# Cross-attention with layer norm: exact zeros among the scores found by a compare with accumulated minimum in place of a logical AND

### What is the reference?

```python
qh = (q @ Wq.T).reshape(B, S, H, dh).transpose(0, 2, 1, 3)      # B 8, S 256, H 16, dh 16
kh = (k @ Wk.T).reshape(B, S, H, dh).transpose(0, 2, 1, 3)
vh = (v @ Wv.T).reshape(B, S, H, dh).transpose(0, 2, 1, 3)
scores = jnp.einsum('bhqd,bhkd->bhqk', qh, kh) / math.sqrt(dh)
scores = jnp.where(mask_pad == 0, NEG, scores)
scores = jnp.tril(scores)
scores = jnp.where(scores == 0, NEG, scores)                    # also a score that is exactly zero
attw = jax.nn.softmax(scores, axis=-1)
out = jnp.einsum('bhqk,bhkd->bhqd', attw, vh)
out = out.transpose(0, 2, 1, 3).reshape(B, S, E)
out = out @ Wo.T + bo
return layer_norm(out + res, gamma, beta)
```

### What was edited?

`score_nonzero` no longer ANDs the bf16 copy with a running tile. It compares the copy with zero, with the minimum of the results accumulated into one column per step; the compare's own 128x3072 result is not read. At the end one reduction over the 16 columns stands in place of the six matmuls, ScalarE's sum and the compare of the total. Two memsets at the start go away.

```diff
-        all_nonzero = sb("all_nonzero", [P, SW], BF16)
-        one_col, total, count_copy = sb("one_col", [P, 1], BF16), sb("total", [1, 1]), sb("count_copy", [1, 512])
+        nonzero, least = sb("nonzero", [P, SW], BF16), sb("least", [P, M])
...
             pv_late(N - 2, last_O[0])
-            pe.wait_ge(s_ones, 4)
-            pe.wait_ge(s_zero, M)
-            for k in range(SW // 512):
-                last = nc.tensor.matmul(count_ps, one_col[:, :], all_nonzero[:, k * 512:(k + 1) * 512],
-                                        start=(k == 0), stop=(k == SW // 512 - 1))
-            last.then_inc(s_count, 1)
             pe.wait_ge(s_tri_dve, 2)
...
             take_o(N - 1, last_O[1], s_last_o)
-            act.wait_ge(s_count, 1)
-            nc.scalar.activation(count_copy[:, :], count_ps, ACT.Identity, bias=0.0, scale=1.0,
-                                 accum_out=total[:, :]).then_inc(s_total, 1)
...
             def score_nonzero(m):
                 dve.wait_ge(s_max, m + 1)
                 after(dve, s_zero, m)
-                nc.vector.tensor_tensor(all_nonzero[:, :], s_copy[m % 2][:, :], all_nonzero[:, :],
-                                        ALU.logical_and).then_inc(s_zero, 1)
+                nc.vector.tensor_scalar(nonzero[:, :], s_copy[m % 2][:, :], 0.0, None, ALU.not_equal, ALU.min,
+                                        accum_out=least[:, m:m + 1]).then_inc(s_zero, 1)
...
-            nc.vector.memset(all_nonzero[:, :], 1.0).then_inc(s_ones, 1)
-            nc.vector.memset(one_col[:, :], 1.0).then_inc(s_ones, 1)
...
-            dve.wait_ge(s_total, 1)
-            nc.vector.tensor_scalar(ok[0:1, 0:1], total[:, :], float(P * SW), None, ALU.is_ge).then_inc(s_ok, 1)
+            dve.wait_ge(s_zero, M)
+            nc.vector.tensor_reduce(ok[:, 0:1], least[:, :], AX_X, ALU.min).then_inc(s_ok, 1)
```

More of the change, by code:

```diff
@@ L112, in cross_attention_layer_norm_kernel @@
         last_y = [s_ps[:, 0, 0:E], s_ps[:, 1, 0:E]]
-        count_ps = Bk[0:1, :]
         ok_ps = A[:, 0:P]
@@ L304, in cross_attention_layer_norm_kernel @@
         s_ones, s_ok, s_okt, s_allok, s_flag = sems("s_ones", "s_ok", "s_okt", "s_allok", "s_flag")
-        s_warm, s_odd, s_late, s_act_warm, s_last_o, s_upper, s_tri_dve, s_count, s_total = sems(
-            "s_warm", "s_odd", "s_late", "s_act_warm", "s_last_o", "s_upper", "s_tri_dve", "s_count", "s_total")
+        s_warm, s_odd, s_late, s_act_warm, s_last_o, s_upper, s_tri_dve = sems(
+            "s_warm", "s_odd", "s_late", "s_act_warm", "s_last_o", "s_upper", "s_tri_dve")
         s_gamma6, s_beta6 = sems("s_gamma6", "s_beta6")
@@ L868, in check_den @@
                 if b == 0:
-                    dve.wait_ge(s_ones, 4)
+                    dve.wait_ge(s_ones, 2)
                 dve.wait_ge(s_den, (b + 1) * T)
```

### What does the profiler show before the change?

How to read it: one execution, slowest core, us unless ns; L and a number is a source line. 1 busy time by engine, 2 the same in 40 slices (tenths; PEclk the granted TensorE clock), 3 DMA queues, 4 the chain that set the end, 5 groups by cost and what they waited for, 6 DMA issues and landing times.

```text
span 168.0 us, 3270 instructions
## 1 busy us (share of the span) xinstructions
PE 144.2 (86%) x1231; PEld 96.1 (57%) x1231; DVE 121.9 (73%) x187; ACT 91.0 (54%) x123; POOL 82.2 (49%) x128
## 2 busy tenths in 40 slices
PE   7898979995999999999999999999999776587611
PEld 7766646663666666656665666666666454363500
DVE  6166564868465898689968896789678987576593
ACT  1327373757249364957395738682878272374300
POOL 5001408050805054874487458746774707989230
PEclk9999999999699999999999999999999999879985
DMA  4895000500060003202230213010101000010203
GB/s 134 271 245 194 4 0 0 187 4 0 0 187 4 2 2 119 72 0 66 89 100 0 66 54 134 4 62 16 47 4 62 2 4 0 2 62 0 66 0 125
DMA packets 10815, 10.05 MB, mean 60 GB/s; under 512 B 680, under 2 KB 10800, under 8 KB 10800
## 3 DMA queue, kind: packets, MB, share of 16 engines
q1 hardware_dynamic: 9440, 9.05, 17.2%
q10 hardware_dynamic: 1360, 0.79, 1.6%
HBM read 7.74 MB, written 2.10 MB: 59 GB/s over the span
## 4 chain that ended last, share of the span: by engine, by line
PE 66%; DVE 10%; ACT 8%; POOL 7%; issue 7%; DVEq 0%; POOLq 0%; ACTq 0%
PE m_ps L479 18%; PE m_ps L548 9%; PE m_ps L497 8%; PE s_ps L507 8%; PE m_ps L576 5%; PE s_ps L513 4%; PE m_ps L555 4%; ACT prob L745 4%; POOL prob L384 3%; PE s_ps L582 3%; ACT o_sb L752 3%; PE m_ps L568 2%; DVE stats L885 2%; POOL xbo L405 2%; DVE y L880 2%
## 5 line engine op out<-in xcount | busy, mean ns | idle before, releaser
L831 DVE TENSOR_SCALAR_CACHE_REDUCE s_copy<-s_ps 128x3072 bf16<-128x3072 f32 x16 | 53.7, 3354 | 16.8 <-PE s_ps L507 16.8
L384 POOL TENSOR_SCALAR_AFFINE_SELECT prob<-prob 128x512 f32<-128x512 f32 (+1 forms) x47 | 35.5, 784 | 54.3 <-ACT prob L745 54.3
L745 ACT ACTIVATE prob<-s_ps,bias 128x2048 f32<-128x2048 f32 (+1 forms) x32 | 47.5, 1537 | 4.0 <-DVE bias L837 4.0
L507 PE MATMUL s_ps<-qz,kT_b 32*128 32x256 f32 (+1 forms) x192 | 32.6, 492 | 2.2 <-ACT prob L745 1.6
L842 DVE TENSOR_TENSOR all_nonzero<-s_copy,all_nonzero 128x3072 bf16<-128x3072 bf16 x16 | 27.9, 1747 | 0.0
L548 PE MATMUL m_ps<-prob,v 128*32 128x256 f32 x240 | 19.7, 398 | 4.6 <-POOL prob L384 3.2
L507 PEld LDWEIGHTS s_ps<-qz,kT_b 32*128 32x128 f32 x192 | 16.0, 189 | 13.3 <-ACT prob L745 7.6
L513 PE MATMUL s_ps<-qz,kT_b 32*128 32x256 f32 x128 | 23.0, 435 | 0.1
L752 ACT COPY o_sb<-m_ps 128x256 f32<-128x256 f32 x30 | 11.2, 372 | 12.2 <-PE m_ps L555 12.2
L479 PE MATMUL m_ps<-xT_b,wq 128*128 128x256 f32 x64 | 16.3, 395 | 1.3 <-ACT o_sb L752 1.2
L497 PE MATMUL m_ps<-wv,cT_b 128*128 128x256 f32 x64 | 15.9, 392 | 0.4 <-ACT o_sb L752 0.2
(11 more groups left out here) (89 smaller groups left out, 179.3 us busy)
## 6 DMA issues: line engine op xcount, KB each, us to landing
xT_b<-in_xT_dram SPq DMA_DIRECT2D x8, 256.0 KB, 3.5
cT_b<-in_cT_dram SPq DMA_DIRECT2D x8, 256.0 KB, 3.6
x_b<-in_x_dram SPq DMA_DIRECT2D x8, 256.0 KB, 3.0
out_dram<-z SPq DMA_DIRECT2D x6, 256.0 KB, 2.1
wq<-in_WqT_dram ACTq DMA_DIRECT2D x2, 128.0 KB, 4.2
wk<-in_WkT_dram ACTq DMA_DIRECT2D x2, 128.0 KB, 4.5
wv<-in_WvT_dram ACTq DMA_DIRECT2D x1, 256.0 KB, 4.5
wo<-in_WoT_dram SPq DMA_DIRECT2D x1, 256.0 KB, 4.1
```

What stands on the lines that cost most here:

```text
L384: pool.affine_select(out=diag, in_=diag, compare_op=ALU.is_ge, fill=0.0, base=0, pattern=[[0, n] for n in free] + [[1, P]], channel_multip ...
L507: return nc.tensor.matmul(s_ps[:, EARLY_BANK[strip], at:at + (heads.stop - heads.start) * S], kT_b[p][rows, j, 0:P], qz[p][rows, j, heads, ...
L745: nc.scalar.activation(prob[m % 2][:, part], s_ps[:, :, :].rearrange("p a n -> p (a n)")[:, part], ACT.Exp, bias=bias[m % 2][:, :], scale= ...
L831: nc.vector.tensor_scalar(s_copy[m % 2][:, :], s_ps[:, :, :].rearrange("p a n -> p (a n)"), SCALE, None, ALU.mult, ALU.max, accum_out=gmax ...
```

### How long did it take before?

| | before |
|---|---|
| time, median of 3 runs | 169.6 us (169.35 to 170.57) |
| profiled execution, own time | 169.82 us |
| profiled execution, span | 168.0 us |
| TensorE matmul busy | 144.2 us (86%) |
| VectorE busy | 121.9 us (73%), 187 instructions |
| ScalarE busy | 91.0 us (54%) |
| GpSimd busy | 82.2 us (49%) |

### Did it help?

Run time went up by 4.0%.

The changed kernel takes 176.66 us (median of four runs, 176.03 to 176.85) against 169.59 us before: ratio 1.0396, 95% interval 1.037 to 1.0422. A run that took over 1.5% longer than the fastest of its kernel counts as slow and is left out of the ratios in this text. The profiled execution spans 175.1 us against 168.0 us, 7.1 us more.

A forecast was written before the change was run, and what follows sets the result against it. The chain that ends last was taken to run mostly through TensorE, crossing VectorE in the odd steps from 5 to 13. The sum was 169.6 + 6.7 + 1.5 - 1.0 = 176.8 us, range 173.0 to 179.0 us.

The forecast's parts named there:

- The price of the compare: `score_nonzero` on VectorE: the accumulating compare runs at the rate of `score_max` (3354 ns), costing 1.6 us more per step.
- The odd steps: Steps 5 to 13, VectorE's residual add: slack of 0.25 us used up, about 1.35 us each on the chain, 6.7 us.
- the even steps take up their share in idle time: Idle time ahead of the next `score_max` (0.98 us) and the division (0.7 us) absorbs the extra; nothing added.
- Step 14: The division follows the compare on VectorE with no idle time and sets the last stretch: 1.5 us more.
- The end: After the last step: the six counting matmuls leave the chain, 1.06 us for the five listed, summed as -1.0 us.
- The other side: The one-source bf16 compare stays fast despite accumulation, 1.75 us or less; odd steps gain nothing; 168.4 us; one in five.

### Why was the prediction right on the loss, and where terms were wrong?

**The price of the compare.** I took the only other accumulating operation of this width, 3354 ns, as the compare's price, and held the accumulation to be the reason. It measured 3341 ns. The same compare without the accumulation measured 948 ns, and with it over half of the columns 1741 ns. The main cause of the 7.1 us is shown by this: the accumulation holds the one-source compare to 1.04 ns a column, at nearly twice the time of the AND that it replaced (1747 ns). The Trainium skill, "VectorE: DVE Perf Modes", section "The perf-mode tier table (the rule you actually need)", lists tensor_scalar on bf16 in SBUF at four elements a cycle and tensor_tensor at two. The plain compare (948 ns) and the AND (1747 ns) agree with that order; the accumulating form is behind both.

**The odd steps, predicted at +6.7 us.** In these steps the residual add, which feeds the division and so TensorE, stands behind the compare in VectorE's program, and it had waited only 0.25 us for TensorE. From step 4 to 14, with its five odd steps, the trace has +6.36 us, 1.27 an odd step and not 1.35: from the start of the operation to the add it was 2.00 us and became 3.27. The size was a little high because the slack was too low: in step 14, where VectorE does not wait, 1.67 us pass from the AND to the next operation, 0.08 less than the AND's own 1.75, so the 2.00 us held 0.33 us of slack and not 0.25; and 3.27 less 2.00 is 1.27. The prediction had the chain cross VectorE in all five odd steps. The chain listed by the profile before crosses at the residual add in steps 5, 7, 9 and 11 only; in step 13 it goes from the exponential to GpSimd. Yet step 13 lost as much: from step 12 to 14 it is +1.38 us, where each pair of steps before has +1.23 to +1.26. That the even steps take up their share in idle time came true: the wait ahead of `score_max` fell from 0.98 to 0.18 us, and from the exponential of step 6 to that of step 7 it is 8.42 us before and 8.41 after. With the accumulating compare over half of the columns this stretch took its old 85.68 us again, which shows that the compare's length sets it.

**Step 14, predicted at +1.5 us.** The stretch from step 14 to 15 measured +1.92 us, of which 1.33 are the compare's. The two parts meet where TensorE starts to multiply by V, behind its wait for GpSimd's triangles; before and after:

```profile
144.74 0.64 PE L548 MATMUL m_ps<-prob,v 128*32 128x256 f32 x8 [3.20 <-POOL prob L384]
...
151.67 1.08 PE L546 MATMUL m_ps<-prob,v 128*32 128x256 f32 x8 [2.93 <-POOL prob L382]
```

That start lies 8.84 us behind the start of the exponential before and 10.17 after. With the AND and no counting matmuls, and with the compare over half of the columns, it is 8.84 us as well; with the compare and the old end 10.16. VectorE's part is as forecast, 1.67 us from the operation to the division became 3.27, or 1.60 more. But GpSimd waits for the residual add behind the division, and that add had 0.23 us of idle time in front of it before and has none now. The other 0.59 us lie behind that start, 2.97 us before and 3.56 after, at a granted clock of 0.61 and 0.50, where 0.50 is the lower of TensorE's two levels, 1.2 GHz. The first eight of these matmuls took 0.64 us before and 1.08 after. This was not in the sum, and it does not need the compare: with the AND and no counting matmuls they took 1.08 us as well, and the part 3.44.

**The end, predicted at -1.0 us.** This is the step that failed: "the six counting matmuls leave the chain". They do so only beside the AND: with the AND kept and the matmuls gone, the stretch from step 15 to the last division took 7.32 us where it was 8.61, and the kernel 168.16 us (ratio 0.9921). Beside the slow compare they were no longer on the chain at all: with the compare in place and the matmuls kept, the stretch is 7.17 us, the same as without them, because VectorE works through it without a break. That this stretch is still 1.44 us shorter than before goes back to GpSimd, by the rows. Its small operations ahead of the last triangles, which ran beside the AND before, are no longer held (the rows stand in the last section), its triangles end 3.28 us behind the start of the exponential and not 4.94, and TensorE, which waited 1.36 us for them before, waits for them no more. What the hold is worth without the counting matmuls shows in two runs: the AND, and the accumulating compare over half of the columns, take 1.72 us each in step 15, but the first of GpSimd's operations takes 1.64 us beside the AND and 0.22 beside the compare, and the stretch 7.32 and 6.85 us.

**What was not in the sum at all.** The profiled execution of the changed kernel has +0.80 us at the start, -1.56 us from step 3 to 4 and +1.02 us behind the last division. The middle one is the granted clock, 0.83 before and 1.00 after, and it does not follow the compare: over the six traces, two of the four with the low clock have the accumulating compare and two do not. The last one is the clock too: the final output projection took 3.30 us at 0.57 against 1.89 at 1.00 before, and with the compare and the old end it took 1.89 at 1.00 again. Why it fell there in one of the six traces was not settled. So 176.8 us forecast against 176.66 measured is partly luck: the compare's loss was 7.69 us (6.36 and 1.33) and not 8.2, these matmuls of step 14 added 0.59, the gain at the end was 0.42 us in this trace (1.44 less 1.02) and not 1.0, and the early stretches gave back 0.76 us.

**The other side, given one chance in five.** A fast compare was to end at 168.4 us with nothing gained in the odd steps; that puts the gain at the end at 1.2 us, where the sum has 1.0. The compare without accumulation is that case: it took 168.87 us, and step 4 to 14 kept its length, 85.77 against 85.68 us, as the residual add waited 1.05 us for TensorE.

### What carries over to other kernels?

Price an operation by a row that shares what sets its rate: here the accumulated result, and not the number of sources, decided, so the other accumulating operation of the trace was the row to read. Then look at what stands directly behind it on its engine and how long that waits for someone else: the few tenths of a microsecond of slack ahead of the residual add set both how much of the loss landed on the chain and that a faster compare gained nothing. A saving elsewhere (the counting matmuls) has to be set against the chain as it is after the loss, since it can have left the chain by then.

### What was not expected of the hardware?

Small operations of GpSimd that come up while VectorE runs the two-source AND take longer. The shift of two columns a partition, beside the AND of step 6 in the kernel before:

```profile
67.29 1.75 DVE L842 TENSOR_TENSOR all_nonzero<-s_copy,all_nonzero 128x3072 bf16<-128x3072 bf16 x1
...
67.93 1.16 POOL L416 TENSOR_TENSOR shift<-nmean,rstd 128x2 f32<-128x2 f32 x1
```

and beside the accumulating compare in the kernel after:

```profile
67.79 3.34 DVE L831 TENSOR_SCALAR_CACHE_REDUCE nonzero<-s_copy 128x3072 bf16<-128x3072 bf16 x1
...
68.56 0.20 POOL L414 TENSOR_TENSOR shift<-nmean,rstd 128x2 f32<-128x2 f32 x1
```

Before, the shift ends as the AND ends (69.09 and 69.04); after, it takes 0.20 us in the midst of the compare. An operation that had begun ahead of the AND was not held: the `rstd` of step 6, from 67.14 on, took 0.72 us, as it does after. In step 15 the first such operation took 1.64 us beside the AND and 0.22 beside the compare:

```profile
147.91 1.64 POOL L411 TENSOR_SCALAR var_e<-agg 128x2 f32<-128x2 f32 x1 [0.41 <-DVE agg L891]
...
155.44 0.22 POOL L409 TENSOR_SCALAR var_e<-agg 128x2 f32<-128x2 f32 x1 [0.99 <-DVE agg L880]
```

Without accumulation the compare holds GpSimd as well: the mean of the `rstd` operations is 1012 ns there, 711 to 713 in the traces with the accumulating compare. The Trainium skill, "GPSIMD Engine Reference", section "8. Key points", says that GpSimd shares its SBUF interfaces with VectorE, in contention with instructions that have two SBUF inputs or run in a two-port mode; the rows of the AND and of the accumulating compare agree.
